# Decoder layer on one core: the mLSTM gates with inputs and weights exchanged as TensorE operands

### Which function is being tuned?

```python
gin = jnp.concatenate([q, k, v], axis=-1)      # q: the stream, k = v: the context
ig = jnp.einsum('bsd,hd->bhs', gin, w_igate) + b_igate[None, :, None]
fg = jnp.einsum('bsd,hd->bhs', gin, w_fgate) + b_fgate[None, :, None]
...
log_f = jax.nn.log_sigmoid(fg)
pcs = jnp.pad(jnp.cumsum(log_f, axis=-1), ((0, 0), (0, 0), (1, 0)))
mat = pcs[..., :, None] - pcs[..., None, :]
log_D = jnp.where(ltr, mat[..., 1:, 1:], -jnp.inf) + ig[..., None, :]
```

### Which lines change?

The transposed inputs become the stationary operand and the gate weights the moving one. For each of the 4 sequences, 4 products with 128x128 stationary and 128x8 moving are accumulated straight into `gates_ps`, where each token lies on its own partition. The copy on ScalarE and the four transposes are dropped. The product stays at phase 2 in `a(n)`; what waited for the copied rows now waits for the gates.

```diff
-            def take_gate_rows(j):
-                act.wait_ge(S["rows_done"], j + 1)
-                act.activation(by_row, log_bank[0:2 * MH, :], ACT.Copy).then_inc(S["rows_out"], 1)
...
                     if k == 2:
                         take_inputs(j, 3)
-                    if k == 3:
-                        take_gate_rows(j)
...
                 if is_group(j):
                     pe.wait_ge(S["max_log_ready"], j + 1)
-                    pe.wait_ge(S["rows_out"], j + 1)
+                    pe.wait_ge(S["gates_done"], j + 1)
...
-            def gate_rows_of(j):
+            def weigh_gates(j):
                 pe.wait_ge(S["yc_out"], GS * (j + 1))
-                for c in range(2 * KC):
-                    last = pe.matmul(log_bank[0:2 * MH, :].rearrange("p (s t) -> p s t", s=GS), gate_w[:, c, :],
-                                     ycT[:, :, c, :], start=(c == 0), stop=(c == 2 * KC - 1))
-                last.then_inc(S["rows_done"], 1)
-
-            def transpose_gates(j):
-                pe.wait_ge(S["rows_out"], j + 1)
-                stand_apart(pe, S["pe_passed"])
                 for s in range(GS):
-                    last = pe.transpose(gates_ps[:, s, :], by_row[:, s * P:(s + 1) * P], ident[0:2 * MH, 0:2 * MH])
+                    for c in range(2 * KC):
+                        last = pe.matmul(gates_ps[:, s, :], ycT[:, s, c, :], gate_w[:, c, :], start=(c == 0),
+                                         stop=(c == 2 * KC - 1))
                 last.then_inc(S["gates_done"], 1)
...
                     if k == 2:
-                        gate_rows_of(j)
+                        weigh_gates(j)
...
-                    if k == 3:
-                        transpose_gates(j)
```

More of the change, by code:

```diff
@@ L364, in layers @@
             number_ready ones_set
-            c_in_loaded c_loaded yc_done yc_out rows_done rows_out gates_done abs_ready
+            c_in_loaded c_loaded yc_done yc_out gates_done abs_ready
             log_f_ready cum_done a_ready aT_done m_lo_ready mT_done
@@ L1713, in transpose_y2 @@
                 elif j + 1 < GROUPS:
-                    pe.wait_ge(S["rows_out"], j + 2)
+                    pe.wait_ge(S["gates_done"], j + 2)
                 for s in range(GS):
```

### Where does the old version spend its time?

The page is one execution under the profiler, slowest core; times in us unless marked ns, Lnnn a source line. Parts: engine busy times, 40 slices in busy tenths (PEclk is TensorE's granted clock), DMA queues, the critical chain, the costliest instruction groups (busy, mean ns, idle before and its releaser), DMA issues.

```text
span 1230.0 us, 23752 instructions
## 1 busy us (share of the span) xinstructions
PE 1018.7 (83%) x7352; PEld 821.2 (67%) x7352; DVE 821.1 (67%) x3231; ACT 645.1 (52%) x2223; POOL 457.1 (37%) x591
## 2 busy tenths in 40 slices
PE   5999999999999999999999999755318999999000
PEld 4788777778878777777877887633206888888000
DVE  6677568678768767867867876835225777777244
ACT  2656665676666675666567666444103444544122
POOL 6200002504413521630540341585435666665211
PEclk9999999999999999999999999855558999999655
DMA  5001000120100120021010010050002222222475
GB/s 188 12 19 35 20 18 19 35 61 6 34 33 19 21 76 19 19 55 42 19 36 18 8 36 29 28 136 18 18 3 70 94 90 91 93 91 74 159 229 171
DMA packets 68882, 68.87 MB, mean 56 GB/s; under 512 B 23062, under 2 KB 62000, under 8 KB 68762
## 3 DMA queue, kind: packets, MB, share of 16 engines
q1 hardware_dynamic: 59594, 48.60, 13.2%
q0 software_dynamic: 9168, 18.77, 4.9%
HBM read 49.31 MB, written 18.03 MB: 55 GB/s over the span
## 4 chain that ended last, share of the span: by engine, by line
PE 62%; DVE 13%; ACT 8%; POOL 7%; DMA 5%; issue 4%; SPq 0%; DVEq 0%; ACTq 0%; POOLq 0%
PE proj_bank L1535 13%; PE acc L1780 8%; PE proj_bank L1547 6%; PE acc L1587 5%; PE prob_bank L1599 4%; PE score_bank L1561 4%; PE prob_bank L1571 4%; ACT big L770 2%; PE proj_bank L1803 2%; PE prob_bank L1803 2%; PE log_bank L1637 2%; DMA early<-y_rows 2%; PE small_bank L1706 2%; PE acc L1776 1%; PE score_bank L1769 1%
## 5 line engine op out<-in xcount | busy, mean ns | idle before, releaser
L1535 PE MATMUL proj_bank<-wx 128*128 128x512 f32 x768 | 213.4, 413 | 13.2 <-ACT big L756 9.3
L770 ACT ACTIVATE big<-big,neg_max 128x128 f32<-128x128 f32 x512 | 198.3, 391 | 16.7 <-DVE neg_max L1034 16.5
L1535 PEld LDWEIGHTS proj_bank<-wx 128*128 128x128 f32 x768 | 135.7, 190 | 52.9 <-ACT big L756 13.1
L749 ACT ACTIVATE big<-proj_bank 128x512 f32<-128x512 f32 x128 | 76.4, 597 | 151.9 <-PE proj_bank L1535 151.9
L647 POOL DMA_INDIRECT pair_table<-pair,place_i x64 | 63.4, 990 | 241.3 <-DVE place_i L1275 225.1
L1054 DVE COPY big<-prob_bank 128x512 f32<-128x512 f32 x128 | 88.1, 688 | 75.5 <-PE prob_bank L1571 75.3
L1030 DVE CUSTOM_DVE_ANT_0 big<-score_bank,mask 128x128 f32<-128x128 f32 x512 | 117.7, 286 | 2.9 <-issue 2.8
L1547 PE MATMUL proj_bank<-wx 128*128 128x256 f32 x726 | 114.9, 295 | 2.8 <-ACT big L749 2.8
L1547 PEld LDWEIGHTS proj_bank<-wx 128*128 128x128 f32 x726 | 95.6, 192 | 10.3 <-ACT big L749 3.4
L770 ACT ACTIVATION_READ_ACCUMULATOR big<-big,neg_max 128x1 f32 x512 | 97.1, 190 | 0.0
L1047 DVE TENSOR_TENSOR big<-big,inv_denom 128x512 f32<-128x512 f32 x128 | 94.0, 735 | 4.4
(11 more groups left out here) (283 smaller groups left out, 2310.1 us busy)
## 6 DMA issues: line engine op xcount, KB each, us to landing
early<-pair_out SPq DMA_DIRECT2D x16, 512.0 KB, 5.0
big<-in_x_dram SPq DMA_DIRECT2D x8, 512.0 KB, 3.5
x_res<-in_x_dram SPq DMA_DIRECT2D x8, 512.0 KB, 3.6
x_res<-in_ctx_dram SPq DMA_DIRECT2D x8, 512.0 KB, 6.1
early<-in_ctx_dram SPq DMA_DIRECT2D x32, 128.0 KB, 2.8
y_rows<-early SPq DMA_DIRECT2D x8, 512.0 KB, 2.9
early<-y_rows SPq DMA_DIRECT2D x8, 512.0 KB, 6.2
out_dram<-early SPq DMA_DIRECT2D x8, 512.0 KB, 3.0
```

The source lines that it names most:

```text
L749: act.activation(qkT[:, q % 2, b, :], proj_bank[:], ACT.Copy).then_inc(S["block_out"], 1)
L770: act.activation(probs[:, k, h, :], probs[:, k, h, :], ACT.Exp, bias=neg_max[:, k, h:h + 1], scale=ATT_SCALE, accum_out=row_sum[:, k, h:h ...
L1535: last = pe.matmul(proj_bank[:], w[:, c, col:col + P], xT_[:, c, :], start=(k == 0), stop=(k == 3 * KC - 1))
```

### How long did it take before?

| | us |
|---|---|
| median of 3 runs | 1233.27 |
| lowest, highest | 1230.41, 1233.84 |
| the profiled execution | 1231.78 |
| its span in the profile | 1230.0 |
| TensorE matmuls busy (PE) | 1018.7 (83%) |
| TensorE weight loads busy (PEld) | 821.2 (67%) |
| VectorE busy (DVE) | 821.1 (67%) |
| ScalarE busy (ACT) | 645.1 (52%) |
| GpSimd busy (POOL) | 457.1 (37%) |

### What was predicted before the run?

TensorE was taken to set the end during attention: about 4.2 us a group removed, 2.7 to 3.4 added, 0.8 to 1.5 won, over seven groups 5.6 to 10.5, nearer the lower; forecast 1228 us, range 1221 to 1234.

### What happened to the run time?

The edit hardly moved the run time (+0.44%).

The changed kernel is slower: 1237.88 us (median of 20 runs, 1234.45 to 1247.45) against 1232.65 us before (20 runs), a ratio of 1.0044 with a 95% interval of 1.0027 to 1.0061. The forecast was 1228 us, with a range of 1221 to 1234.

The account below looks back on a forecast made before the run.

Parts of the forecast that it names:

- TensorE sets the end around the gates: While attention runs, the chain of waits around a group's gates is PE piece after PE piece, 339.52 to 351.36 us.
- The change takes away 4.2 us for a group: Per group: gate product 3.53 us, four row transposes 0.34, late neighbours 0.15 and 0.19, about 4.2 us together.
- the lateness of two neighbours: Behind the old product, probability transposes take 0.59 us, elsewhere 0.44; behind the gate transposes, the projection takes 0.91, elsewhere 0.72.
- The new product costs 2.7 to 3.4 us: A group's 16 new products make 32 records, at 85 to 105 ns each, so 2.7 to 3.4 us.
- The strongest way to slower: Each load in the new product costs its full 192 ns: 6.1 us a group against 4.2, kernel 1246 us; slower had 0.10.
- A group wins 0.8 to 1.5 us, seven groups 5.6 to 10.5: Net win per group on TensorE; seven groups count, as TensorE is not the limit at the last; nearer the lower.
- The gates are ready some nine microseconds earlier, and that wins nothing: Gates ready about nine microseconds earlier win nothing by themselves, since their sum stays in its place in TensorE's order.
- ScalarE's table loads behind the gates swallow a part of the win: Behind the gates, ScalarE's table loads were to take back part of the 5.6 to 10.5 us; no size given.

### Why was the prediction wrong?

**The cause.** The kernel became slower by 5.2 us because the stretch of 32 products with 8 moving columns brought TensorE's granted clock from 1.00 down to 0.50 at its end or right behind it, in six of the seven groups inside attention. The attention products there, which set the end, took 1.28 us for six that take 0.71 at full clock. With 64 columns in place of 8, all loads and records kept, the clock stayed up and the kernel took 1228.7 us. With the 8 columns kept and the product in four parts between attention's products, it took 1228.7 us too. Before the change it took 1232.65 us beside the changed kernel's 1237.88, and 1233.82 beside these two kernels. All 20 runs of the two took 1232.36 us or less, all 20 of the changed kernel 1234.45 or more. Over the whole span the mean granted clock was 0.892 to 0.901 in the 20 runs of the changed kernel and 0.905 to 0.914 in 19 of the kernel before (0.901 to 0.909 in the two others); this mean also counts what comes behind attention.

**TensorE sets the end around the gates.** Right. The product stands in the chain of waits before and after, and what it and its neighbours win or lose in a group shows in the end.

**The change takes away 4.2 us for a group: the old product, the transposes and the lateness of two neighbours.** Right. With the clock kept up by 64 moving columns in place of 8 the two neighbours took 0.44 and 0.72 us, as they do elsewhere, where before they took 0.59 and 0.91.

**The new product costs 2.7 to 3.4 us, at the pace of a float32 product with 65 columns.** Right in kind and a little short in size: it took 3.47 us with 8 columns and 3.52 with 64, so the loads set the pace, at 108 to 110 ns a record. The Trainium skill, "TensorE: Matmul & The Clock Gate", section "LDWEIGHTS (loading the stationary operand)", puts a load at its columns divided by 1.2, in ns, an estimate of 107 ns for 128 columns; the trace agrees with 108 where the 32 records stand together, and shows 99 where eight stand alone. The strongest way to slower in the forecast, 192 ns for each load, did not happen: a load lasts 187 to 192 ns, but one follows another every 108, so loads overlap.

**A group wins 0.8 to 1.5 us, seven groups 5.6 to 10.5.** This is the step that failed. The sum took durations from rows at full clock and put them into a stretch which did not keep it. It put the granted clock behind the new product at no change, without a reason. The way from the product to the end of the second projection behind it took 10.77 us in a group before, and 10.08 with the clock kept up by 64 columns: a gain of 0.69 us in work, which is itself below the 0.8 of the forecast, as the product costs 3.5 us. Seven groups at 0.69 are 4.8 us won. In the changed kernel the same way took 13.16 us in the first group, 11.56 to 11.66 in five, and 10.08 in the one where the clock stayed up. That is 81.2 us for the seven, against 75.4 before: 10.6 us paid to the clock for 4.8 won, 5.8 us more. The kernel before has one stretch of 3.4 us at half clock of its own inside attention, at 522.8 us, which the changed kernel does not have. Priced like the others, at 11.56 - 10.08 = 1.48 us, it leaves 4.3 us, an estimate; the two profiled spans differ by 4.4 (1230.0 and 1234.4), and the medians by 5.2. These durations come from one profiled execution of each kernel, and in others the clock may fall in more or fewer groups.

**The gates are ready some nine microseconds earlier, and that wins nothing.** The nine are misread: the old gate transposes ended at 349.38 us, and a product of 2.7 to 3.4 us started at 339.52 would end 6.5 to 7.2 us before that. That it wins nothing no run speaks against: with the product in four parts the gates are ready at phase 3, as before the change, and that kernel takes as long as the one that has them ready at phase 2 and the clock kept up.

**ScalarE's table loads behind the gates swallow a part of the win.** Not seen: at the group at 340 us, from the end of the second projection to the first product behind ScalarE's work it was 7.44 us before and 7.44 with the clock kept up by 64 columns, so the 0.69 us were still there.

**The size without the clock.** The forecast of 1228 us is close to what the exchange is worth when the clock is not lost: 1228.7 us in both ways of keeping it, 5.1 or 5.2 less than the kernel before beside them, where 5.6 to 10.5 were forecast. So the exchange that was priced was right but for its size, and a cost that was not priced turned the sign.

### What carries over to other kernels?

Before a wide moving operand is exchanged for a thin one, price the clock as well as the records: here 3.5 us of products whose time goes into loads, with 8 columns moving in each, left the work behind them at half clock. Two ways kept the clock: portions of 0.79 us between wide products, and 64 columns in place of 8, which cost next to nothing as the loads set the pace (3.52 us against 3.47). When a piece that did not change takes longer in the trace than elsewhere, as the 1.28 us for 0.71 here, look at the granted clock of that stretch, not at the busy share, which was full throughout.

### What did the runs show of the hardware that was not expected?

The granted clock fell with no idle time on TensorE: from 343.5 to 347.0 us PE and PEld were both counted busy for the whole stretch, and from 347.0 to 350.4 us the clock was 0.50. With the same records and loads and 64 columns each it stayed at 1.00. The Trainium skill, "TensorE: Matmul & The Clock Gate", section "What's actually happening", says that the gate goes by how busy the array has been recently. Read as the profile's busy share, that would have kept the clock up here and the kernel near 1228.7 us; the trace shows it down behind a stretch with a full share, and the kernel at 1237.88 us. The more familiar fall was there as well: before the change TensorE sat idle for 1.92 of 4.80 us while VectorE normalized, and the clock behind it was at half (windows of the kernel before: us, busy us of PE, PEld, DVE, ACT and POOL with instructions, granted TensorE clock, DMA share, GB/s):

```profile
518.00:522.80 4.80, 2.88 (x19) 2.18 (x18) 4.45 (x25) 3.62 (x11) 3.96 (x6) 0.99 0.00 0
522.80:526.20 3.40, 3.40 (x21) 2.73 (x21) 2.11 (x6) 1.79 (x10) 1.75 (x3) 0.51 0.00 0
```

The kernels with 64 columns and with the product in four parts show such falls too, one and two, behind idle time of this kind and away from the gates. But not every idle time of this kind brings one: 1.92 us at 419.7 us before the change left the clock at 1.00, and so did the same idle time at 424.5 and 524.0 us in the changed kernel.
